# Attention layers 0 and 3: the products stay by columns, two heads to a column tile, with the softmax sums in a second bank

**Profile.** One profiled execution on the slowest core, in us unless ns is written; L12 is line 12 of the kernel. 1 busy time (PEld: TensorE's weight loads), 2 busy tenths in 40 slices (PEclk: granted clock), 3 DMA queues, 4 the chain that ended last, 5 costly groups with the idle time before them and its releaser, 6 DMA issues.

```text
span 1332.8 us, 22185 instructions
## 1 busy us (share of the span) xinstructions
PE 1140.6 (86%) x9318; PEld 897.9 (67%) x9318; DVE 706.3 (53%) x1397; ACT 419.5 (31%) x679; POOL 206.1 (15%) x178
## 2 busy tenths in 40 slices
PE   8799979989899999999999937999799971699980
PEld 2688856767556588787869726777577760588880
DVE  3577756868566734245344665878667842011112
ACT  2365644375222233040313212111366620111110
POOL 1101111301511100000000022444201114100005
PEclk9999999999899999999999967999889975799995
DMA  8000004000000000000000010000000002788823
GB/s 295 5 2 2 2 1 195 1 1 1 1 1 0 0 1 2 0 2 0 2 1 1 1 39 0 1 1 0 0 2 2 1 1 96 299 300 299 299 95 95
DMA packets 19388, 68.45 MB, mean 51 GB/s; under 512 B 5161, under 2 KB 11910, under 8 KB 13666
## 3 DMA queue, kind: packets, MB, share of 16 engines
q1 hardware_dynamic: 14802, 61.60, 12.4%
q0 software_dynamic: 4496, 5.54, 1.4%
HBM read 59.10 MB, written 8.00 MB: 50 GB/s over the span
## 4 chain that ended last, share of the span: by engine, by line
PE 66%; DVE 17%; issue 6%; ACT 5%; POOL 4%; DMA 1%; DVEq 0%; POOLq 0%; ACTq 0%; SPq 0%
PE ps L806 11%; PE ps L1232 6%; PE ps L1342 5%; PE ps L1335 5%; PE ps L796 4%; PE ps L1217 3%; PE ps L1081 3%; PE ps L888 3%; PE ps L1182 2%; PE ps L820 2%; PE ps L1283 2%; PE ps L1194 2%; PE ps L1204 2%; PE ps L776 2%; PE ps L876 2%
## 5 line engine op out<-in xcount | busy, mean ns | idle before, releaser
L682 POOL TENSOR_TENSOR var_eps<-moments,c_eps 92x4 f32<-92x4 f32 x32 | 10.1, 315 | 800.5 <-DVE mean L1745 800.4
L1232 PE MATMUL ps<-work,w2a 128*128 128x368 f32 x256 | 80.1, 473 | 3.6 <-issue 3.6
L1686 ACT ACTIVATE work<-ps 128x512 f32<-128x512 f32 x38 | 22.7, 597 | 162.8 <-PE ps L1335 162.8
L1232 PEld LDWEIGHTS ps<-work,w2a 128*128 128x128 f32 x256 | 48.3, 190 | 33.8 <-issue 4.2
L1416 ACT ACTIVATE work<-work 92x736 f32<-92x736 f32 x64 | 52.3, 819 | 16.5 <-DVE work L1836 16.4
L1283 PE MATMUL ps<-wf,work 128*92 128x256 f32 x192 | 51.1, 411 | 6.2 <-DVE h L2199 5.4
L2290 DVE COPY work<-ps 128x256 f32<-128x256 f32 x19 | 8.1, 425 | 91.1 <-PE ps L1326 91.1
L888 PE MATMUL ps<-ident,work 92*92 92x92 f32 x512 | 49.8, 250 | 4.8 <-ACT work L1416 4.7
L1443 ACT COPY work<-ps 92x736 f32<-92x736 f32 x64 | 46.5, 770 | 22.7 <-PE ps L888 22.7
L1754 DVE TENSOR_TENSOR h<-h,ps 92x1024 f32<-92x1024 f32 x20 | 24.3, 1216 | 53.7 <-PE ps L1241 24.6
L888 PEld LDWEIGHTS ps<-ident,work 92*92 92x92 f32 x512 | 43.0, 127 | 13.0 <-ACT work L1416 8.0
(11 more groups left out here) (317 smaller groups left out, 2720.5 us busy)
## 6 DMA issues: line engine op xcount, KB each, us to landing
w2a<-in_W SPq DMA_DIRECT2D x20, 1024.0 KB, 7.1
w<-in_W SPq DMA_DIRECT2D x10, 1024.0 KB, 7.3
wf<-in_W SPq DMA_DIRECT2D x8, 1024.0 KB, 7.4
w2a<-in_w2a SPq DMA_DIRECT2D x1, 4096.0 KB, 12.3
w2a<-in_w SPq DMA_DIRECT2D x2, 1280.0 KB, 5.1
sorted_x<-zrow SPq DMA_DIRECT2D x19, 128.0 KB, 2.7
work<-sorted_x SPq DMA_DIRECT2D x19, 128.0 KB, 7.2
sorted_y<-work POOLq DMA_DIRECT2D x19, 128.0 KB, 5.3
```

The lines of the kernel that those rows point to most:

```text
L1232: last = pe.matmul(pb[:, m, 0:CH], wt[:, j, m * P:(m + 1) * P], a2_uv[:, b, j, :], start=(b == 0 and j == 0), stop=(b == 1 and j == 7))
```

**Starting point.**

| what | us |
|---|---|
| median of three executions | 1333.29 |
| the profiled execution | 1334.81 |
| its span in the trace | 1332.8 |
| PE busy in the span (DVE, ACT, POOL) | 1140.6 (706.3, 419.5, 206.1) |
| window 100 to 120 us, layer 0's attention: PE, DVE, ACT busy | 19.92, 14.22, 10.08 |
| window 1020 to 1040 us, layer 3's attention: PE, DVE, ACT busy | 19.88, 16.10, 13.76 |
| window 59 to 190 us: PE, DVE, ACT busy | 126.48, 92.85, 77.92 |
| window 940 to 1080 us: PE, DVE, ACT busy | 133.90, 96.77, 79.89 |

**Computes.**

```python
# layer 0: 16 heads of 16, 32 further columns per head shared by queries and keys
q = (x @ Wq + bq).reshape(B, S, H, Dh)      # k and v likewise
r = (x @ Wr + br).reshape(B, S, H, Dr)
q = jnp.concatenate([q, r], axis=-1)
k = jnp.concatenate([k, r], axis=-1)
scores = jnp.einsum('bqhd,bkhd->bhqk', q * scale, k)
attn = jax.nn.softmax(scores, axis=-1)
out = jnp.einsum('bhqk,bkhd->bqhd', attn, v).reshape(B, S, H * Dh)
return out @ Wo + bo
# layer 3: 16 heads of 16, causal
att = jnp.einsum('bhqd,bhkd->bhqk', q, k) * (1.0 / HEAD_DIM)
att = jnp.where(causal[None, None], att, -jnp.inf)
att = jax.nn.softmax(att, axis=-1)
y = jnp.einsum('bhqk,bhkd->bhqd', att, v)
y = y.transpose(0, 2, 1, 3).reshape(Bq, Tq, Cq)
return y @ W_proj.T + b_proj
```

**Patch.** The value columns of a head are now 16 values and 16 zeros, with the values on the lower half for even heads and on the upper half for odd heads. Two heads accumulate in the same 32 partitions, so that the result has the layout in which the output projection reads it. The sums are made by a second set of products with a weight of ones and zeros (`one_half`) into the second bank, where each sum stands on all 16 partitions of its head. VectorE then takes the reciprocal of 128 x 184 sums and multiplies, and writes the operand of the output projection, which now has two buffers, one per chunk parity. The transposes back to rows (PR), the transposes of the rows (oT), and ScalarE's copies for both are gone, and the pipeline is one step shorter.

```diff
@@ TensorE
-                    for n in sorted(range(H0), key=head_of):
-                        hd = head_of(n)
-                        last = pe.matmul(pb[hd % 4 * VW:hd % 4 * VW + VW, 0, hd // 4 * T:(hd // 4 + 1) * T],
-                                         v1[:, k % G, hd, :], pT[:, k % 2, n, :], start=True, stop=True)
+                    for kb in range(KB):
+                        for e in range(2):
+                            for part in range(2):
+                                for i in range(4):
+                                    hd = 8 * kb + 2 * i + e
+                                    wt = one_half[:, e, :] if part else v1[:, k % G, hd, :]
+                                    last = pe.matmul(pb[i * VW:i * VW + VW, part, kb * T:(kb + 1) * T], wt,
+                                                     pT[:, k % 2, head_of(hd), :], start=(e == 0), stop=(e == 1),
+                                                     skip_group_check=True)
                     done(last, unit)
-                def back(k):
-                    pb = slots.take(pe, ("PR", k), ("PV", k))
-                    for n in range(H0 // 4):
-                        last = pe.transpose(pb[0:T, 0, n * P:(n + 1) * P], pvT[:, k % 2, n * T:(n + 1) * T],
-                                            ident[:, :])
-                    done(last, ("PR", k))
-                def outputs_T(u):
-                    pb = slots.take(pe, ("oT", u), *(("PR", G * u + g) for g in range(G)))
-                    for g in range(G):
-                        for kb in range(KB):
-                            last = transpose_group(pb, o_[:, g, :], g, kb)
-                    done(last, ("oT", u))
                 def projected(u):
-                    slots.emptied(pe, ("oT", u))
-                    pb = slots.take(pe, ("y", u))
-                    done(rows_by_w(pb, oT, w_o), ("y", u))
+                    pb = slots.take(pe, ("y", u), *(("PV", G * u + g) for g in range(G)))
+                    done(rows_by_w(pb, oT[u % 2], w_o), ("y", u))
@@ ScalarE
-                def outputs_T(u):
-                    pb = slots.filled(sc, ("oT", u))
-                    free(sc.copy(oT, pb[:, :, 0:CH]), ("oT", u))
...
-                    if p_v is not None:
-                        pb = slots.filled(sc, ("PV", p_v))
-                        free(sc.copy(pvT[:, p_v % 2, :], pb[:, 0, 0:CH]), ("PV", p_v))
@@ VectorE
-                    free(v.tensor_tensor(v1[:, :, :, 0:D0], flat(pb, 1024)[0:T].rearrange(
-                        "p (g h d) -> p g h d", g=G, h=H0),
-                        b_v.rearrange("p (h d) -> p h d", h=H0).unsqueeze(1).to_broadcast([T, G, H0, D0]),
-                        ALU.add), ("v", u))
+                    for e in range(2):
+                        last = v.tensor_tensor(v1[:, :, e:H0:2, e * D0:(e + 1) * D0], flat(pb, 1024)[0:T].rearrange(
+                            "p (g h d) -> p g h d", g=G, h=H0)[:, :, e:H0:2, :],
+                            b_v.rearrange("p (h d) -> p h d", h=H0)[:, e:H0:2, :].unsqueeze(1).to_broadcast(
+                                [T, G, H0 // 2, D0]), ALU.add)
+                    free(last, ("v", u))
-                def rows_out(k):
-                    pb = slots.filled(v, ("PR", k))
-                    o = pb[0:T, 0, 0:H0 * VW].rearrange("p (h d) -> p h d", h=H0)
-                    chain(v.reciprocal(rec[:, k % 2], o[:, :, D0:D0 + 1].rearrange("p h a -> p (h a)")))
-                    free(v.tensor_tensor(o_[:, k % G, :].rearrange("p (h d) -> p h d", h=H0), o[:, :, 0:D0],
-                                         bc(rec[:, k % 2], T, H0, D0), ALU.mult), ("PR", k))
+                def columns_out(k):
+                    pb = slots.filled(v, ("PV", k))
+                    o, sums = (pb[:, n, 0:KB * T].rearrange("p (b t) -> p b t", b=KB) for n in range(2))
+                    chain(v.reciprocal(rec[:, k % 2], sums))
+                    free(v.tensor_tensor(oT[k // G % 2][:, :, k % G * T:(k % G + 1) * T], o, rec[:, k % 2], ALU.mult), ("PV", k))
```

More of the change, by code:

```diff
@@ L78, in steps @@
 def steps():
-    for k in range(NGROUP + 3):
-        yield (k, *(k - n if 0 <= k - n < NGROUP else None for n in range(4)))
+    for k in range(NGROUP + 2):
+        yield (k, *(k - n if 0 <= k - n < NGROUP else None for n in range(3)))
 def at_step(k):
@@ L90, in at_step @@
             u if g == 2 and inside else None,
-            u - 1 if g == 3 and inside and u > 0 else None,
             u - 1 if g == 3 and inside and 0 < u < NCHUNK - 1 else None)
@@ L97, in attn @@
     def attn(n_qk):
-        for k, s, t, p, r in steps():
-            qk, v, x, o, y = at_step(k)
+        for k, s, t, p in steps():
+            qk, v, x, y = at_step(k)
             if k == 0:
@@ L104, in attn @@
                 yield from (("S", s, half) for half in range(2))
-            if o is not None:
-                yield ("oT", o)
             if k > 0 and qk is not None:
@@ L116, in attn @@
                 yield ("v", v)
-            if r is not None:
-                yield ("PR", r)
             if x is not None:
@@ L121, in attn @@
         last = NCHUNK - 1
-        yield from (("y", last - 1), ("oT", last), ("y", last))
+        yield from (("y", last - 1), ("y", last))
     def attn2():
@@ L577, in attn_views @@
             v1 = view(w2a, 5120, G, H0, VW, parts=T)
-            pvT = view(act, 5888, 2, CH)
             p_ = view(act, 6976, 2, H0, T, parts=T)
             pT = view(act, 9920, 2, H0, T, parts=T)
-            o_ = view(act, 12864, G, D, parts=T)
-            oT = view(act, 3680, KB, CH)
+            oT = [view(act, at, KB, CH) for at in (3680, 12864)]
             mx = view(act, 13888, 2, 2, 4, parts=T)
-            rec = view(act, 13904, 2, H0, parts=T)
-            return v1, pvT, p_, pT, o_, oT, mx, rec
+            rec = view(act, 13904, 2, KB, T)
+            one_half = view(act, 14280, 2, VW, parts=T)
+            return v1, p_, pT, oT, mx, rec, one_half
         aq, ak, ar = view(act, 0, 2, CH), view(act, 736, 2, G, 2, T), view(act, 2208, 4, CH)
@@ L830, in attention @@
             def attention(layer, nb, w_qk, w_v, w_o):
-                v1, pvT, p_, pT, o_, oT, mx, rec = attn_views(layer)
+                v1, p_, pT, oT, mx, rec, one_half = attn_views(layer)
                 def queries_keys(u):
@@ L924, in attention @@
-                for k, s_, t_, p_v, r_ in steps():
-                    qk, v_, x, o, y = at_step(k)
+                    for kb in range(KB):
[7 more added lines that the diff above has]
+                                                     skip_group_check=True)
@@ L926, in attention @@
+                    done(last, unit)
+                def projected(u):
+                    pb = slots.take(pe, ("y", u), *(("PV", G * u + g) for g in range(G)))
+                    done(rows_by_w(pb, oT[u % 2], w_o), ("y", u))
+                for k, s_, t_, p_v in steps():
+                    qk, v_, x, y = at_step(k)
                     if k == 0:
@@ L930, in attention @@
                         scores(s_)
-                    if o is not None:
-                        outputs_T(o)
                     if k > 0 and qk is not None:
@@ L943, in attention @@
                         values(v_)
-                    if r_ is not None:
-                        back(r_)
                     if x is not None:
@@ L948, in attention @@
                 projected(NCHUNK - 2)
-                outputs_T(NCHUNK - 1)
                 projected(NCHUNK - 1)
@@ L1866, in attention @@
                         values(v_)
-                    if r_ is not None:
-                        rows_out(r_)
+                    if p_v is not None:
+                        columns_out(p_v)
                 for u in (NCHUNK - 2, NCHUNK - 1):
@@ L1874, in _ @@
             Where.stage = "attn0"
-            v.memset(attn_views(0)[0][:, :, :, D0:D0 + 1], 1.0)
-            v.memset(attn_views(0)[0][:, :, :, D0 + 1:VW], 0.0)
+            for e in range(2):
+                v.memset(attn_views(0)[0][:, :, e:H0:2, (1 - e) * D0:(2 - e) * D0], 0.0)
+                v.memset(attn_views(0)[-1][:, e, e * D0:(e + 1) * D0], 1.0)
+                v.memset(attn_views(0)[-1][:, e, (1 - e) * D0:(2 - e) * D0], 0.0)
             for _ in loop(v, "attn0"):
@@ L2222, in _ @@
             Where.stage = "attn3"
-            v.memset(attn_views(3)[0][:, :, :, D0:D0 + 1], 1.0)
-            v.memset(attn_views(3)[0][:, :, :, D0 + 1:VW], 0.0)
+            for e in range(2):
+                v.memset(attn_views(3)[0][:, :, e:H0:2, (1 - e) * D0:(2 - e) * D0], 0.0)
+                v.memset(attn_views(3)[-1][:, e, e * D0:(e + 1) * D0], 1.0)
+                v.memset(attn_views(3)[-1][:, e, (1 - e) * D0:(2 - e) * D0], 0.0)
             for _ in loop(v, "attn3"):
```

**Effect.** Slower: a run takes 1.7% more time than it did.

The changed kernel took 1354.64 us, the median of four executions (1353.03 to 1355.77), against 1332.16 us for the kernel before (four executions, 1326.72 to 1334.24). The ratio is 1.0174 with a 95% interval of 1.0141 to 1.0208: slower by about 22 us. The span of the profiled execution grew from 1332.8 to 1351.3 us, by 18.5 us. The executions of the kernel before, here and beside the experiments, fall in two groups, 1325.4 to 1328.8 and 1331.0 to 1335.1 us; the profiled one, 1334.81 us, is of the upper group, so differences of a few microseconds between kernels are read from stages of the traces and not from the totals alone.

What follows compares the result with a forecast made beforehand. The prediction took both attention stages as bound by TensorE, with VectorE close behind and gating it through PSUM slots. It summed +4 (layer 0) + 11 (layer 3) - 3 (given back) = +12 us to 1345 us, range 1333 to 1360.

Steps and rivals of the forecast that it cites:

- TensorE's sum is nearly nil: TensorE, per attention layer: 12.3 us more for doubled product instructions, 9.1 + 3.2 = 12.3 us less from transposes.
- The reciprocal costs 1.3 us and the multiply 0.35: VectorE, per group: reciprocal of 184 instead of 16 elements a row, about 1.3 us; multiply from 0.42 to perhaps 0.35.
- VectorE's added work is not hidden: VectorE, both attention layers: 1.0 us more per group, 32 us in all, a real cost; VectorE also releases the product's slot.
- The counter-case of the forecast: Added work fits VectorE's idle time in projection steps, shorter chain removes TensorE's bubbles: about 1328 us; chance of faster 0.08.
- About 4 us lost in layer 0: Layer 0's steps without chunk work: TensorE takes about 4.8 us, VectorE needs 5.4; long steps let it catch up.
- About 11 us lost in layer 3: Layer 3's attention: TensorE's step is shorter, VectorE goes from 80% to about 95% busy; about 3 us lost per chunk.
- 2 to 3 us given back by ScalarE's missing copies and the shorter drain: ScalarE loses two copies and the drain shortens, but a layer's last addition waits for GpSimd: only 2 to 3 us back.

**Why the prediction was right in its direction and short in its size.**

The main cause of the measured 22 us is the longer reciprocal on VectorE, put behind the copy of the values and ahead of the release of a PSUM slot. It makes TensorE wait, longest once per chunk, 1.63 us each time in layer 3's attention, and two stretches at half clock come with these waits. With that one order swapped on VectorE, and nothing else, the kernel took 1340.4 us beside 1352.7 us for the changed kernel and 1334.0 for the kernel before. With the reciprocal cut to 16 elements a row it took 1339.0 us beside 1332.8 for the kernel before.

The forecast was 1345 us, that is 12 us slower; measured were 1354.6 us against 1332.2. Below, a stage's length is split into waiting (TensorE idle), clock (the time that a granted clock below full speed costs) and work (TensorE's busy time as if at full clock). Point by point:

- **TensorE's sum is nearly nil.** Right. The products of a group took 1.40 us in the chain of waits, where 1.54 was forecast, and the transposes that paid for them are gone. TensorE's work in layer 3's attention was 110.6 us after and 110.2 before.
- **The reciprocal costs 1.3 us and the multiply 0.35.** Right: 1.299 and 0.350 us. An element costs (1299 - 247) / (184 - 16) = 6.3 ns here, five times the 1.25 ns of the subtraction of the maximum (920 ns for 736 elements).
- **VectorE's added work is not hidden.** Right for the order of the changed kernel. With the reciprocal made long in the kernel before, and nothing else changed, the kernel took 1344.9 us against 1332.8, and TensorE's waiting in layer 3's attention rose from 3.1 to 11.1 us. But with the order swapped, 12.3 of the 18.7 us by which the changed kernel was slower beside it went, with VectorE's work unchanged. The counter-case of the forecast, that the added work fits into VectorE's idle time, is in great part true of that order.
- **About 4 us lost in layer 0.** The size was near, 3.0 us in the trace, but by luck. The forecast put the loss into the steps without chunk work, where VectorE would be slower than TensorE. There TensorE never waited for the multiply. It waited three times 0.98 us, once per chunk, in the step behind the projection of the values; with the swapped order these waits were gone and the stage was only 0.2 us longer than before.
- **About 11 us lost in layer 3.** This is the step that failed. The stage grew by 17.3 us, of which waiting is 6.7 us, less than forecast, and 10.3 us are clock, a term that the sum did not have. The forecast reasoned from VectorE's busy share, 80% going to about 95%. In fact VectorE was busy for 107.0 of 137.4 us, 78%, against 91.2 of 120.1, 76%, before, and 82% in 1012 to 1072 us, where the clock was full. It was not full: it sat idle up to 2.45 us at a time ahead of work that was ready, because its instructions come in a fixed order. Of the 7.3 us for which TensorE waited for the multiply, 4.9 were the three waits of 1.63 us behind the projection of the values.
- **2 to 3 us given back by ScalarE's missing copies and the shorter drain.** The drain gave less. In layer 3, from the start of the last transpose of the probabilities to the start of the last addition took 14.4 us before (1068.6 to 1082.95 us) and 13.9 after (1086.7 to 1100.59). That addition waited 3.71 us for GpSimd in both. What the missing copies gave was not measured by itself.

The clock needs its evidence told in full, as only part of it is shown. Layer 3's attention opens in every trace with waits of about 1.4 and 0.8 us and a stretch at half clock; what follows is about the time behind it. The changed kernel had three waits of 1.63 us there in each of its two traces, and two of the three were followed by half clock within 2 us, the same two in both. Three edits took these waits away: the short reciprocal, the swapped order, and ScalarE's copy of the products, which lets the slot go in VectorE's place. With the first two both stretches went too; with the third one went, and the other began 1.1 us before the end of the stage. So the two stretches hang on VectorE's length and order, and with them 8.5 us. That the length of a wait is what brings the clock down is not shown, and there are cases against it. With half of the products left out there were three waits of 1.64 us again: one was followed by half clock, and another stretch followed waits of 1.02 and 1.08 us that lay 5 us apart. In layer 0, single waits of 1.24 us were not followed by half clock in the kernel before and in the one with ScalarE's copy, and a wait of 0.94 us was followed by it within 2 us with the short reciprocal (181 us) but not with the swapped order (180 us). The Trainium skill, "TensorE: Matmul & The Clock Gate", section "A second HAM failure mode: psum-queue depth-cycling", says that frequent short idle times between groups of matmuls can make the clock swing between its two levels. In the kernel before with the long reciprocal, 8.0 us more of such waits, none for the multiply over 0.7 us, came without an added stretch. What decides between the cases is open.

Also open is the rest: the best variant of the change, with the swap, is still 6.4 us over the kernel before. Its trace has 3.6 us more waiting, 1.7 us more lost clock (in the stretch of the opening) and 1.0 us more work in layer 3's attention.

**What to carry to other kernels.**

When an instruction grows on an engine that lets buffers go, don't stop at its busy share: look in the timeline for what stands ahead of it in that engine's order, and for how long the slot is held after its data is ready. Put work whose input is already there ahead of work that waits for an input still to come. And give the clock a term of its own beside the waits: 8.0 us of added short waits cost only their own time here, while the edit that removed three waits of 1.63 us gave back 3.1 us of waiting and 8.6 us of clock. The sum of the waits does not tell which of the two it will be.

**What the runs showed of the hardware that was not expected.**

- The product instructions (92 x 32 weights, 92 columns moving) follow each other no faster in longer runs: at full clock, 32 of them started within 0.60 us and 64 within 1.23 us, 19 to 20 ns apart in both. That a group took 0.77 and 1.40 us in the chain of waits, so less than twice as long, is the end of the last instruction, which is paid once.
- Three waits of 1.63 us at the same place of a chunk were not equal in effect: the first and the third were followed by half clock (7 and 10 us long), the second not, in two traces of the same kernel.
- The reciprocal costs the same from PSUM and from SBUF (1299 and 1294 ns for 128 x 184), and so does the multiply (350 ns in both).
- The kernel with the swapped order spread over 8.6 us in 10 executions (1336.02 to 1344.64), while the changed kernel spread over 3.6 us in 8 (1352.32 to 1355.93).
